# Eleven filler matmuls in TensorE's pauses around the last state sums and the output projection of a Mamba block, in a decoder layer on eight cores

## The chip, the cores and the metric

The kernel runs on the 8 cores of one Trainium2 chip, two cores for each of four batches. The cores do not talk to each other. The metric is the device time of the slowest core, in microseconds (us).

## What is computed

One decoder layer for `x` of 4 x 512 x 128, in fp32: a Mamba block, then two attentions, then a mixture of eight experts, each behind a layer norm and added to `x`.

```python
def step(h, inp):                      # Mamba: 256 channels, 16 states, 512 steps
    dt_t, B_t, C_t, x_t = inp
    dA = jnp.exp(dt_t[..., None] * A)
    dBx = dt_t[..., None] * B_t[:, None, :] * x_t[..., None]
    h = dA * h + dBx
    y_t = jnp.sum(h * C_t[:, None, :], axis=-1)
    return (h, y_t)
...
y = ys.transpose(1, 0, 2) + xc * Dp
y = y * _silu(z)
return jnp.einsum('bld,de->ble', y, W_out)
...
x = x + _L0_attn_ref(_layernorm(x, axis=-1), ...)              # Mamba
x = x + _L0_xattn_ref(_layernorm(x, axis=-1), ctx, ctx, ...)   # self, then cross attention
x = x + _L0_ffn_ref(_layernorm(x, axis=-1), ...)               # 8 experts
```

## The kernel before

Each core holds a whole batch's 512 tokens for the Mamba block (as two chunks of 256 steps; the first half of a core with the early tokens is zeros) and returns 256 of them. Everything stays in SBUF. Instructions are issued by hand: each engine has one written order, and semaphores ("signals", with named steps) connect them. There is no scheduler, so an engine that waits holds back all that is written behind it on that engine.

The scan goes over `order`: chunk 0 and 1, in each eight pairs of states (`PAIRS = 8`), so 16 steps `(c, p)`, the last being `(1, 7)`. For each step:

- ScalarE computes the decays (L598) and half of two diagonal matrices, GpSimd the other half (L469).
- TensorE multiplies these with the inputs into two PSUM banks (`drive`, L1134): banks 0 and 1 or 2 and 3 in turn.
- VectorE scans (`scan`, L818) and then weighs the states with C (`weigh`, L835). C is spread over the partitions by TensorE (`spread_c`, L1142 to L1151) into bank 4, for the last step into bank 0, and for that one it waits until the scan of step `(1, 6)` has read banks 0 and 1.
- The weighed states are summed: some by TensorE into bank 5 with the identity as weights (`sum_states`, L1154 to L1164, which awaits the weighing), some by GpSimd into `ysum` (L487), which TensorE then adds to bank 5 (`add_pool_sum`, L1168 to L1171). VectorE adds the two halves of the last step itself (L916), and `sum_states(1, 7)` awaits that.

When a chunk is summed, VectorE gates bank 5 with silu(z) into `yz` (`gate_y`, L844), and TensorE projects it (`project_out`, L1177 to L1181) into bank 6. For chunk 1 VectorE does the rest of one key split (L859) and two additions for the values (L874) ahead of the gate. After the projection come the residual (L849), the statistics of the layer norm (L771 and L774), the scaling (L779), the turning by TensorE (`turn_xn`, L1049) and the projections for the attention (`project_kv`, L1203 to L1212).

`keep_busy(n, bank)` (L1051 to L1054) exists before: it issues n bf16 matmuls of a 128x512 tile of zeros (`busy`) by itself into a PSUM bank that nobody reads. It is called in several places of TensorE's order, among them 10 at the very start, and `keep_busy(8, 3)` just behind `project_out(1)` (L1259). In the loop (L1228 on) there is no call.

The last stretch of TensorE's order around the change is: `spread_c(1, 7)`, `sum_states(1, 6)`, `add_pool_sum(1)`, `sum_states(1, 7)`, the wait for the values (L1257), `project_out(1)`, `keep_busy(8, 3)`, `turn_xn(1)`, `keep_busy(2, 3)`, `project_kv(1)`.

Of the kernel before, what the change touches and what calls it, by code (L numbers as in the profile page):

```python
# [88 lines left out]
def decoder_kernel(nc, x, ctx_tokens, w_in_d, cw_row, w_xp_d, w_bc_d, w_dt_d, cols_d, rows_d, mats_d, w1_d, w2_d, b2_d, out):  # L89
    ctx = ExitStack()  # L90
    with ctx:
# [154 lines left out]
        order = [(c, p) for c in range(NCH) for p in range(PAIRS)]  # L246
        nxt = lambda c, p, k=1: order[order.index((c, p)) + k] if order.index((c, p)) + k < len(order) else None
# [797 lines left out]
        def _(pe):  # L1045
# [5 lines left out]
            def keep_busy(n, bank):  # L1051

                for _ in range(n):
                    mm(ps[:, bank, :], busy[:, 0:P], busy[:, :], start=True, stop=True)  # L1054
# [54 lines left out]
            def turn_u(c):  # L1109
                pe.wait_ge(dt_sb.sem, dt_sb.at((c, "u")))  # L1110
                pe.wait_ge(bc_split.sem, bc_split.at((c, "rest")))
                for t in range(CT):
                    for d in range(DT):
                        last = tr(ps[:, 7, t * DI + d * P:t * DI + (d + 1) * P], u[:, d, tile(t)])
                ut_ps.by(last, c)

            def drive(c, p):

                k = order.index((c, p))
                for d in diags:  # L1120
                    pe.wait_ge(d.sem, d.at((c, p)))
                pe.wait_ge(ut_sb.sem, ut_sb.at(c))
                if back(c, p, DRIVE_RING):
                    pe.wait_ge(scanned.sem, scanned.at(back(c, p, DRIVE_RING)))
                elif k == 1:

                    pe.wait_ge(xp_sb.sem, xp_sb.at((1, "dt")))
                    pe.wait_ge(bc_split.sem, bc_split.at((1, "rest")))
                else:
                    pe.wait_ge(silu.sem, silu.at("z"))  # L1130
                for d in range(DT):
                    bank = ps[:, DT * (k % DRIVE_RING) + d, :].rearrange("p (n t) -> p n t", n=2)
                    for t in range(CT):
                        last = mm(bank[:, :, tile(t)], uT[:, c, t, tile(d)], diag[:, k % DIAG_RING, 2 * t:2 * t + 2, :].rearrange("p n t -> p (n t)"),  # L1134
                                  start=True, stop=True)
                        if c and t == 0:

                            pe.wait_ge(carry.sem, carry.at(p))
                            mm(bank[:, :, 0:1], ident[:, :], carried[:, p, d, :], start=False, stop=True, skip_group_check=True)
                drive_ps.by(last, (c, p))  # L1140

            def spread_c(c, p):  # L1142
                pe.wait_ge(bc_split.sem, bc_split.at((c, "p2")))
                if c_bank(c, p) != c_bank(0, 0):

                    pe.wait_ge(scanned.sem, scanned.at(back(c, p)))
                elif back(c, p):
                    pe.wait_ge(weighed.sem, weighed.at(back(c, p)))
                for n in range(2):
                    at = N + 2 * p + n  # L1150
                    last = mm(ps[:, c_bank(c, p), chunk(n)], select[:, at:at + 1].to_broadcast([PARTS * 2 * N, P]), bcs[:, c, :], start=True, stop=True)  # L1151
                c_ps.by(last, (c, p))

            def sum_states(c, p):  # L1154
                if not PE_SUMS[c, p]:
                    return
                if p == 0 and c:
                    pe.wait_ge(gated.sem, gated.at(c - 1))
                if (c, p) == order[-1]:
                    pe.wait_ge(weighed.sem, weighed.at("added"))  # L1160
                else:
                    pe.wait_ge(weighed.sem, weighed.at((c, p)))
                for n in PE_SUMS[c, p]:
                    last = mm(two(ps[:, 5, :]), ident[:, :], wy[:, order.index((c, p)) % W_RING, :, n, :], start=(p == 0 and n == 0),  # L1164
                              stop=(p == PAIRS - 1 and n == PE_SUMS[c, p][-1]))
                pe_summed.by(last, (c, p))

            def add_pool_sum(c):  # L1168

                pe.wait_ge(pool_summed.sem, pool_summed.at((c, PAIRS - 2, POOL_SUMS[c, PAIRS - 2][-1])))  # L1170
                mm(two(ps[:, 5, :]), ident[:, :], ysum[:, :, :], start=False, stop=False)  # L1171

            def add_dp(c):
                for d in range(DT):
                    mm(ps[:, 5, chunk(d)], diag_dp[:, d, :], xc[:, c, d, :], start=False, stop=False)

            def project_out(c):  # L1177
                pe.wait_ge(gated.sem, gated.at(c))
                for t in range(CT):
                    for d in range(DT):  # L1180
                        last = mm(ps[:, 6, tile(t)], yz[:, d, tile(t)], w_out[:, d, :], start=(d == 0), stop=(d == DT - 1))  # L1181
                out_ps.by(last, c)

            def turn_xn(c):
                pe.wait_ge(a_xn.sem, a_xn.at((c, CT - 1)))
                for t in range(CT):
                    last = tr(ps[:, 6, 256 + t * P:256 + (t + 1) * P], axn[:, CT * c + t, :])
                axnt_ps.by(last, c)

            def turn_ctx():  # L1190
                pe.wait_ge(ctx_in, 32)
                pe.wait_ge(ut_sb.sem, ut_sb.at(1))
                tr(ps[:, 7, 0:P], ctok[:, 0, :])
                ct_ps.by(tr(ps[:, 7, P:SK], ctok[0:SK - P, 1, :], SK - P), "ct")

            def project_ctx():
                pe.wait_ge(ct_sb.sem, ct_sb.at("ctx4"))
                pe.wait_ge(mats_in, 16)
                proj_ps.by(mm(ps[:, 7, 0:SK], mat("wk2"), ctxT[:, :], start=True, stop=True), "k2")
                mm(ps[:, 7, 256:256 + P], ctxT[:, 0:P], mat("wv2"), start=True, stop=True)  # L1200
                proj_ps.by(mm(ps[:, 7, 256 + P:512], ctx4[:, :, :].rearrange("d c k -> d (c k)"), mat("wv2"), start=True, stop=True), "v2")

            def project_kv(c):  # L1203
                pe.wait_ge(axnt.sem, axnt.at(c))
                if c == 0:
                    pe.wait_ge(ctx_sb.sem, ctx_sb.at("v2"))
                if c:
                    pe.wait_ge(split.sem, split.at(("k0", "rest")))
                    proj_ps.by(mm(ps[:, 0, 0:NQ], mat("wq1"), axnT[:, chunk(c)], start=True, stop=True), "q")
                proj_ps.by(mm(ps[:, 7, 256:512], mat("wk1"), axnT[:, chunk(c)], start=True, stop=True), f"k{c}")  # L1210
                for t in range(CT):
                    last = mm(ps[:, 2 if c else 6, tile(t)], axnT[:, tile(CT * c + t)], mat("wv1"), start=True, stop=True)  # L1212
                proj_ps.by(last, f"v{c}")
# [14 lines left out]
            for s in order:  # L1228
                if nxt(*s):
                    spread_c(*nxt(*s))  # L1230
                if s == (1, 0):
                    sum_states(0, PAIRS - 1)
                if nxt(*s, 3):
                    drive(*nxt(*s, 3))


                if s == (1, 1):
                    sum_states(1, 0)
                if s[1] == PAIRS - 1:
                    add_pool_sum(s[0])  # L1240
                if s not in ((0, PAIRS - 1), (1, 0)):
                    sum_states(*s)
                if s[1] == 3:
                    add_dp(s[0])
                if s == (0, 1):
                    turn_u(1)
                if s == (0, 6):
                    turn_ctx()
                if s == (0, 7):
                    project_ctx()  # L1250
                if s == (1, 1):
                    project_out(0)
                if s == (1, 4):
                    turn_xn(0)
                if s == (1, 5):
                    project_kv(0)
            pe.wait_ge(v_sb.sem, v_sb.at(("v", CT - 1)))  # L1257
            project_out(1)
            keep_busy(8, 3)  # L1259
# [344 lines left out]
```

## Time and profile before

| what | us |
|---|---|
| median of 3 runs | 221.72 |
| lowest and highest | 221.03 and 222.66 |
| the profiled execution's own time | 222.22 |
| span of its slowest core (core 0), first to last instruction | 220.5 |

The profile is of one execution, on all eight cores; its page shows the slowest. Engines are PE (TensorE matmuls), PEld (its weight loads), DVE (VectorE), ACT (ScalarE) and POOL (GpSimd). L1164 is line 1164 of the kernel. An fp32 matmul shows as two records. Ends of matmuls are modelled, and matmuls are pipelined, so the next can start before the recorded end of one. PEclk is the granted TensorE clock as a share of full speed (1.00 is 2.4 GHz, 0.50 is 1.2 GHz); a value between is a mean over a stretch in which it changed. A pause of an engine is given in brackets, with what ended it.

### The profile page before, as it was taken

What the parts mean: (1) busy time and instruction counts of PE and PEld (TensorE: products, weight loads), DVE (VectorE), ACT (ScalarE), POOL (GpSimd) and SP (SyncE); (2) the same over time, 40 slices, a digit from 0 to 9 for tenths busy, and PEclk for the clock granted to TensorE, in tenths of its full rate; (3) what the DMA queues carried; (4) which work ended last, traced back from release to release, by engine and by line L of the source; (5) the groups of instructions that cost most, each with busy time, mean ns of one, the idle gap of its engine ahead of it and who ended that gap; (6) DMA issues with size and microseconds to landing.
All of it is one profiled execution on the core that took longest, in us unless ns stands there. A gap on an engine that the chain in (4) does not pass through costs nothing.

```text
span 220.5 us, 3707 instructions; the slowest of 8 cores (216.6 to 220.5 us)
## 1 busy us (share of the span) xinstructions
PE 196.7 (89%) x1395; PEld 132.8 (60%) x1402; DVE 134.1 (61%) x238; ACT 105.9 (48%) x230; POOL 54.8 (25%) x91
## 2 busy tenths in 40 slices
PE   7299998599989998696899899989899999999994
PEld 2186657367567876333566455654444575899994
DVE  2592598989999799955577986113386244312122
ACT  3313859939736834100488565640352601445350
POOL 6993081167782776420000000000000000000000
PEclk9769999889999999959999999999999999999999
DMA  6846980000000010052300000000000000000000
GB/s 99 226 161 183 309 268 9 1 0 0 0 0 3 21 43 3 3 57 38 33 4 3 1 4 0 4 0 3 0 3 3 1 3 0 3 0 3 0 0 24
DMA packets 5545, 8.37 MB, mean 38 GB/s; under 512 B 2247, under 2 KB 4889, under 8 KB 5145
## 3 DMA queue, kind: packets, MB, share of 16 engines
q1 hardware_dynamic: 5529, 8.15, 15.1%
q8 instruction: 11, 0.18, 0.3%
q14 instruction: 5, 0.04, 0.1%
HBM read 6.88 MB, written 0.13 MB: 32 GB/s over the span
## 4 chain that ended last, share of the span: by engine, by line
PE 64%; DVE 25%; issue 4%; DMA 4%; ACT 1%; SPq 1%; DVEq 0%; ACTq 0%
DVE hs L818 10%; PE ps L1517 7%; PE ps L1510 6%; PE ps L1134 6%; PE ps L1054 5%; PE ps L1069 4%; DVE wy L835 4%; DMA w_in<-in_w_in 4%; PE ps L1164 3%; PE ps L1348 3%; DVE negm L940 3%; PE ps L1279 3%; PE ps L1334 2%; PE ps L1305 2%; PE ps L1357 2%
## 5 line engine op out<-in xcount | busy, mean ns | idle before, releaser
L818 DVE TENSOR_TENSOR_SCAN hs<-dA,ps 128x1024 f32<-128x1024 f32 x16 | 36.4, 2279 | 3.5 <-PE ps L1134 3.5
L1134 PE MATMUL ps<-diag,uT 128*128 128x256 f32 x128 | 36.1, 409 | 1.2 <-issue 1.0
L598 ACT ACTIVATE dA<-dts,a_neg 128x255 f32<-128x255 f32 x64 | 27.0, 496 | 2.6 <-DVE hs L818 2.6
L1134 PEld LDWEIGHTS ps<-diag,uT 128*128 128x128 f32 x128 | 22.9, 199 | 5.3 <-issue 2.6
L487 POOL TENSOR_TENSOR ysum<-ysum,wy 128x512 f32<-128x512 f32 x16 | 20.3, 1272 | 10.5 <-DVE wy L835 9.9
L1054 PE MATMUL ps<-busy 128*128 128x512 bf16 x75 | 21.1, 405 | 1.7 <-DVE dA L765 1.2
L940 DVE TENSOR_REDUCE negm<-ps 128x1 f32<-128x384 f32 (+1 forms) x32 | 18.6, 618 | 4.1 <-PE ps L1306 3.9
L747 ACT ACTIVATE wy<-ps,cols 128x256 f32<-128x256 f32 x32 | 13.1, 469 | 13.0 <-PE ps L1517 11.3
L711 ACT ACTIVATE hs<-ps 128x896 f32<-128x896 f32 x16 | 14.7, 917 | 9.3 <-PE ps L1336 9.2
L835 DVE TENSOR_TENSOR wy<-hs,ps 128x1024 f32<-128x1024 f32 x16 | 19.1, 1197 | 0.0
L1517 PEld LDWEIGHTS ps<-w,wy 128*128 128x128 f32 x128 | 16.3, 192 | 0.8 <-issue 0.2
L1040 DVE SCALAR_TENSOR_TENSOR w_conv<-ps,wte,w_conv 128x128 f32<-128x128 f32 x16 | 4.9, 346 | 19.2 <-PE ps L1517 19.2
L1517 PE MATMUL ps<-w,wy 128*128 128x128 f32 x128 | 16.5, 276 | 0.0
L1510 PE MATMUL ps<-w_conv,w 128*128 128x256 f32 x64 | 16.1, 382 | 0.0
L469 POOL TENSOR_TENSOR diag<-ident,bt 128x256 f32<-128x256 f32 x16 | 10.2, 644 | 20.3 <-DVE wy L835 9.7
L1164 PE MATMUL ps<-wy,ident 128*128 128x512 f32 x22 | 13.0, 685 | 1.7 <-DVE wy L835 1.7
L1054 PEld LDWEIGHTS ps<-busy 128*128 128x128 bf16 x82 | 8.0, 104 | 9.0 <-issue 2.6
L1510 PEld LDWEIGHTS ps<-w_conv,w 128*128 128x128 f32 x64 | 11.2, 191 | 1.1
L1151 PE MATMUL ps<-bcs,select 96*128 96x256 bf16 x32 | 6.2, 276 | 6.0 <-DVE wy L835 6.0
L614 ACT ACTIVATE diag<-ident,bt 128x128 f32<-128x128 f32 x32 | 10.9, 391 | 0.1
L1069 PE MATMUL ps<-xnT,w_conv 128*128 128x256 f32 x32 | 9.1, 451 | 1.9 <-DVE w_conv L886 1.9
L1305 PE MATMUL ps<-k_stack,q_stack 89*128 89x384 bf16 (+1 forms) x32 | 10.3, 357 | 0.4 <-DVE negm L940 0.2
(227 smaller groups left out, 321.8 us busy)
## 6 DMA issues: line engine op xcount, KB each, us to landing
w<-in_w SPq DMA_DIRECT2D x2, 2048.0 KB
mats<-in_mats SPq DMA_DIRECT2D x1, 1028.0 KB, 8.8
k_stack<-parts_k SPq DMA_DIRECT2D x11, 64.0 KB
hs<-in_cw SPq DMA_DIRECT2D x1, 512.0 KB, 6.5
k_stack<-parts_k SPq DMA_DIRECT2D x9, 38.5 KB
x_tok<-in_x SPq DMA_DIRECT2D x2, 128.0 KB, 3.7
w_in<-in_w_in SPq DMA_DIRECT2D x1, 256.0 KB, 7.8
rows<-in_rows SPq DMA_DIRECT2D x1, 196.0 KB, 8.7
```

The lines of the kernel that those rows point to most:

```text
L487: pool_summed.by(pool.tensor_tensor(ysum[:, :, :], so_far, new, ALU.add), (c, p, n))
L598: last = nc.scalar.activation(dA[:, order.index((c, p)) % DA_RING, d, n, 1:CH], dts[:, c, d, 1:CH], ACT.Exp, scale=a_neg[:, d, 2 * p + n:2 ...
L818: last = nc.vector.tensor_tensor_scan(hs[:, p, :, :, :].rearrange("p d n t -> p (d n t)"), dA[:, k % DA_RING, :, :, :].rearrange("p d n t ...
L835: weighed.by(nc.vector.tensor_tensor(wy[:, k % W_RING, :, :, :].rearrange("p d n t -> p d (n t)"), hs[:, p, :, :, :].rearrange("p d n t -> ...
L940: s_max.by(nc.vector.tensor_reduce(negm[:, h // GH, i, h % GH:h % GH + 1], ps[:, n % MAX_RING, 0:CH + P * (i + 1)].unsqueeze(1), AX.X, ALU ...
L1054: mm(ps[:, bank, :], busy[:, 0:P], busy[:, :], start=True, stop=True)
L1069: last = mm(ps[:, c, chunk(d)], w_conv[:, k, tile(d)], xnT[:, c * CH + k:c * CH + k + CH], start=(k == 0), stop=(k == CONV - 1))
L1134: last = mm(bank[:, :, tile(t)], uT[:, c, t, tile(d)], diag[:, k % DIAG_RING, 2 * t:2 * t + 2, :].rearrange("p n t -> p (n t)"), start=Tru ...
L1164: last = mm(two(ps[:, 5, :]), ident[:, :], wy[:, order.index((c, p)) % W_RING, :, n, :], start=(p == 0 and n == 0), stop=(p == PAIRS - 1 a ...
L1305: mm(ps[:, n % MAX_RING, 0:w], q_stack[0:KMAX, h, tile(i)], k_stack[0:KMAX, h, 0:w], start=True, stop=False)
L1510: up_ps.by(mm(ps[:, n // 2 % 4, chunk(n % 2)], w1[:, e, tile(f)], fxnT[:, :], start=True, stop=True), (e, f))
L1517: last = mm(ps[:, 4 + e % 2, tile(t)], h1[:, (e * FC + f) % H1_RING, tile(t)], w2[:, e, f, :], start=(f == 0), stop=(f == FC - 1))
```

## The change

Three calls of `keep_busy` are added to TensorE's order, into bank 1: six fillers behind the last `spread_c`, two between `sum_states(1, 6)` and `add_pool_sum(1)`, and three between `sum_states(1, 7)` and the wait ahead of `project_out(1)`. Nothing else changes.

```diff
--- before.py
+++ after.py
@@ -1228,6 +1228,8 @@
             for s in order:
                 if nxt(*s):
                     spread_c(*nxt(*s))
+                    if nxt(*s) == order[-1]:
+                        keep_busy(6, 1)
                 if s == (1, 0):
                     sum_states(0, PAIRS - 1)
                 if nxt(*s, 3):
@@ -1237,6 +1239,8 @@
                 if s == (1, 1):
                     sum_states(1, 0)
                 if s[1] == PAIRS - 1:
+                    if s == order[-1]:
+                        keep_busy(2, 1)
                     add_pool_sum(s[0])
                 if s not in ((0, PAIRS - 1), (1, 0)):
                     sum_states(*s)
@@ -1254,6 +1258,7 @@
                     turn_xn(0)
                 if s == (1, 5):
                     project_kv(0)
+            keep_busy(3, 1)
             pe.wait_ge(v_sb.sem, v_sb.at(("v", CT - 1)))
             project_out(1)
             keep_busy(8, 3)
```

## Rows read from the trace of the kernel before

**Rows 1.** Spans and mean granted TensorE clock of all cores.

```profile
core 0: 220.5 us, clock 0.961
core 1: 217.8 us, clock 0.969
core 2: 219.6 us, clock 0.969
core 3: 216.6 us, clock 0.976
core 4: 216.9 us, clock 0.976
core 5: 219.9 us, clock 0.969
core 6: 218.4 us, clock 0.977
core 7: 218.0 us, clock 0.967
```

**Rows 2.** Chain that ended last, core 0: start us, us, what.

```profile
94.15 2.08 PE ps L1164 x2
96.23 1.71 PE ps L1171 x2
97.93 1.72 PE ps L1164 x2
...
100.51 1.14 PE ps L1181 x8
```

**Rows 3.** Timeline of PE, core 0: start, length, line, operation [idle before].

```profile
92.03 0.39 PE L1151 MATMUL ps<-bcs,select 96*128 96x256 bf16 x2
94.15 2.08 PE L1164 MATMUL ps<-wy,ident 128*128 128x512 f32 x2 [1.74 <-DVE wy L835]
```

**Rows 4.** Busy time by stretch, core 0: engines (x count), PEclk, DMA, GB/s.

```profile
93.00:93.50 0.50, 0.00 (x0) 0.00 (x0) 0.50 (x1) 0.00 (x0) 0.48 (x1) 0.74 0.00 0
...
100.00:100.50 0.50, 0.00 (x0) 0.02 (x1) 0.50 (x2) 0.00 (x0) 0.00 (x0) 0.93 0.00 0
```

**Rows 5.** Timeline of PE, core 6, the same stretch.

```profile
94.18 1.12 PE L1164 MATMUL ps<-wy,ident 128*128 128x512 f32 x2 [1.74 <-DVE wy L835]
95.53 1.12 PE L1171 MATMUL ps<-ysum,ident 128*128 128x512 f32 x2 [0.23 <-POOL ysum L487]
96.49 1.02 PE L1164 MATMUL ps<-wy,ident 128*128 128x512 f32 x2
98.39 1.13 PE L1181 MATMUL ps<-mats,yz 128*128 128x128 f32 x8 [0.88 <-DVE yz L844]
```

**Rows 6.** Busy time by stretch, core 6, columns as in rows 4.

```profile
94.10:98.40 4.30, 3.12 (x7) 1.01 (x7) 3.53 (x8) 0.00 (x0) 1.27 (x1) 1.00 0.60 60
98.40:104.00 5.60, 4.66 (x24) 2.88 (x26) 2.23 (x9) 1.06 (x4) 0.00 (x0) 1.00 0.45 55
```

**Rows 7.** Fillers: all of core 0 (min/median/max ns), its first ten, eight of core 1.

```profile
L1054 PEld LDWEIGHTS ps<-busy x82: 95/98/181, 1.2 to 186.5; 128*128 128x128 bf16 x82
L1054 PE MATMUL ps<-busy x75: 376/379/634, 1.2 to 186.8; 128*128 128x512 bf16 x75
...
1.19 3.95 PE L1054 MATMUL ps<-busy 128*128 128x512 bf16 x10 [1.19 <-DVE dA L765]
...
98.78 1.89 PE L1054 MATMUL ps<-busy 128*128 128x512 bf16 x8
```

**Rows 8.** Timeline of PE, core 5: first sum and projection.

```profile
94.58 2.08 PE L1164 MATMUL ps<-wy,ident 128*128 128x512 f32 x2 [1.74 <-DVE wy L835]
...
99.91 1.13 PE L1181 MATMUL ps<-mats,yz 128*128 128x128 f32 x8 [0.88 <-DVE yz L844]
```

**Rows 9.** Timeline of PE, core 2: first sum and projection.

```profile
94.37 2.08 PE L1164 MATMUL ps<-wy,ident 128*128 128x512 f32 x2 [1.74 <-DVE wy L835]
...
99.67 1.13 PE L1181 MATMUL ps<-mats,yz 128*128 128x128 f32 x8 [0.88 <-DVE yz L844]
```

## The prediction

> **What bounds the kernel now.** I read the spans of the eight cores first [rows 1], because the time is that of the slowest: core 0 has 220.5 us, cores 5 and 2 follow with 219.9 and 219.6, core 6 has 218.4, the rest at most 218.0. No engine is the bound of the whole; what counts is which wait ends last in the stretch that the diff touches. So the chain of waits of core 0 comes next [rows 2]. From 94.15 to 101.65 it is one string: three sums on TensorE (L1164 for pair 6, L1171 for GpSimd's part, L1164 for the last pair), the gate on VectorE in the gap before 100.51, the output projection (L1181). Nothing runs beside them that the chain needs. The three sums are alike, 512 columns of fp32 against the identity, and each holds the chain for 1.71 us or more.
>
> The timeline of TensorE around them [rows 3] shows a pause of 1.74 us ahead of the first sum: the C of the last pair has been spread, and the weighing of pair 6 is awaited. The clock by half microseconds [rows 4] says what happened in that pause: the granted clock is 0.74 over 93.0 to 93.5, so it fell from full (2.4 GHz) to half (1.2 GHz) there, and it is back between 100.0 and 100.5 (0.93), after all three sums. The fall lies just ahead of the string, the return behind its last sum, and the sums run at half clock throughout.
>
> Core 6 is the control. Same program, same pause of 1.74 us, but there the clock reads 1.00 all through the sums and the projection [rows 5, 6]. Its three sums start at 94.18, 95.53 and 96.49, and the projection at 98.39: 98.39 - 94.18 = 4.21 us from first sum to projection, against 100.51 - 94.15 = 6.36 on core 0 [rows 2, 5]. The fall costs core 0 6.36 - 4.21 = 2.15 us.
>
> Behind the projection everything is rigid. Span less projection start gives 220.5 - 100.51 = 119.99 on core 0, 218.4 - 98.39 = 120.01 on core 6 [rows 1, 2, 5]. What is won before the projection comes out at the end in full, and whatever else the attention waits for (the key parts, whose DMAs are issued behind the gate) moves with it, or binds no more on core 6, which is already there, than on core 0.
>
> **The change, part by part.** Nothing is removed or moved; eleven matmuls of bf16 zeros, 128x512, with their weight loads are added, in three places. No semaphore is given or awaited by them, and bank 1 is free: the scan that read it is awaited by the spread of C just ahead.
>
> Price of one: eight such fillers behind core 1's projection lie in 1.89 us, and one lasts 0.379 by its record (median), so they start (1.89 - 0.379)/7 = 0.216 us apart at full clock [rows 7]. The recorded end of a matmul is later than the next one's start: on core 6 the second sum ends by record at 95.53 + 1.12 = 96.65, and the third starts at 96.49 [rows 5], so work can follow 0.16 before a recorded end.
>
> The Trainium skill (TensorE: Matmul & The Clock Gate, Part 3, The mechanism) has a weight load run under a matmul in flight only where their row groups differ, and a filler takes all rows. By that rule a filler would cost 0.216 + 0.098, its load being 0.098 [rows 7], the two between the sums would overrun by 0.24 us, and the sum below would be 220.7. The trace says otherwise here: 82 loads of 0.098 fit beside matmuls that start 0.216 apart, so I go by the row.
>
> Six fillers ahead of the first sum: the spread of C ends at 92.03 + 0.39 = 92.42 by record, so they can start at 92.26 and take 6 x 0.216 = 1.30, until 93.56. The sum waits for VectorE until 94.15 [rows 3]. Cost nothing, cover the pause, 0.59 us to spare.
>
> Two between first sum and GpSimd's part: at full clock (core 6's times) the first sum ends at 94.18 + 1.12 - 0.16 = 95.14, two fillers take until 95.57, and GpSimd lets the next sum start at 95.53 [rows 5]. Cost 0.04 us at full clock. At half clock there is no pause to hide in on core 0: the sums there follow one another at once [rows 2].
>
> Three ahead of the projection: last sum ends at 96.49 + 1.02 - 0.16 = 97.35, fillers until 98.00, the projection waits for the gate until 98.39 [rows 5]. Cost nothing, 0.39 to spare.
>
> Gain: from below nothing (core 6 has none to get), from above 2.15 (core 0). I take the full cure on each core: first sum + 4.21 + 0.04, as on core 6. The reason is that on core 6 the clock held through the same pause without any filler, and 1.30 of the 1.74 us is now filled on every core; what is left of the pauses in the string is 0.59 and 0.39 us, and behind the projection core 6 read 1.00 too [rows 6].
>
> Core by core, sum start + 4.25 + rest:
> core 0: 94.15 + 4.25 + 119.99 = 218.4;
> core 5: 94.58 + 4.25 + (219.9 - 99.91 = 119.99) = 218.8 [rows 1, 8];
> core 2: 94.37 + 4.25 + (219.6 - 99.67 = 119.93) = 218.6 [rows 1, 9];
> core 6: 218.4, as before; the others, at most 218.0 now, can only shorten.
> So the slowest core becomes core 5, and the span falls by 220.5 - 218.8 = 1.7 us, less than core 0 alone wins: core 5 has a shorter fall to lose (99.91 - 94.58 = 5.33, so 1.08).
>
> **How it stands to the time.** The profiled execution took 222.22 us, 1.72 outside its span of 220.5; less 1.7 gives 220.5. The median of the three runs is 221.72, 0.5 lower; less 1.7 gives 220.0, and less core 5's 1.08, if such a core was the slowest in them (219.9 + 1.72 = 221.6), 220.6. I say 220.4 us. It lies nearer the first and third, since without the fall the slowest core's time no longer depends on how long the fall is, and the late starters among the cores set it each time.
>
> **The rivals.**
> *More is won.* In a run whose slowest core has the long fall, and whose other cores start the sums early, all of 2.15 shows: 221.72 - 2.15 = 219.6, or less by chance of the start. For it: core 0, the slowest here, has the long fall. Against it: core 6 without a fall and core 5 with a short one stand at 218.4 and 218.8 afterwards and cap it.
>
> *Nothing comes of it.* The clock holds in the first pause and falls in a later one instead, say around the projection: at half clock the projection's 1.14 us grows by nearly as much, and its eight fillers delay the turning of x behind them by up to 8 x 0.18 (0.395 - 0.216 each). That eats the 1.7, and the time stays at 221.7 to 222.2. Against it: core 6 passes those pauses at 1.00 [rows 6].
>
> *Slower.* The clock falls in the first pause all the same, because matmuls on zeros do not keep it. Then the two fillers between the sums lie on the path, as these sums are back to back at half clock [rows 2], and the three ahead of the projection outgrow their pause. A filler while the clock was low or rising took (3.95 - 0.379)/9 = 0.40 us at the kernel's start [rows 7]. Two cost 0.80; three take 1.2 in a pause of 100.51 - 97.93 - 1.72 = 0.86, so 0.34 more. That is 1.14 us on core 0: 222.22 + 1.14 = 223.4. If the clock is gone before the first filler, six take 2.4 in 1.89 us (92.26 to 94.15), 0.5 more: 223.9. It decides at the first sum: the clock must still be full at 94.15. Against it: core 6, where it was so with no filler at all.
>
> **How the numbers follow.** Forecast as above 0.78 (219.5 to 221.3 by the two references and the gain of 1.08 to 2.15); more than that 0.10; nothing 0.07; slower 0.05. The range 219.4 to 221.5 leaves out a part of the first rival, most of the second and the third, under 2 in 10. About 1% (2.2 us) is what a measurement of this kernel can tell from no change, and the forecast gain of 1.3 lies inside it. Faster by over 1% (below 219.5): 0.12, the first rival and the edge of the forecast. Within 1%: 0.85, holding the forecast, nothing, and the slower case at 223.4 to 223.9. Slower by over 1%: 0.03, only if a second fall comes on top of that.
>
> **What would show it.** In the new profile the granted clock should read 1.00 from 92 to 104 us on all cores, the three sums should start about 0.96 to 1.4 us apart, and the projection 4.2 to 4.3 us behind the first sum on each core, with 120.0 us from there to the end. If a core still reads 0.50 during the sums, the cure failed; if the distance is well over 4.25 at full clock, the fillers overrun their pauses; if a low stretch appears behind the projection, the fall has moved. It is wrong as a whole if all of this holds and the slowest core is still above 219.5 us of span, because its sums start later than 94.6.

## The result and the profile after

| | before | after |
|---|---|---|
| median, us (10 runs each) | 222.00 | 220.78 |
| lowest and highest, us | 221.03 and 222.66 | 220.30 and 221.28 |
| ratio, 95% interval | | 0.9949 (0.9933 to 0.9965) |
| profiled execution: time, span of the slowest core, us | 222.22, 220.5 | 220.30, 218.5 |

The kernel is 0.51% faster, 1.1 us by the ratio: a small gain, clear of noise, within 1%. The slowest core of the profiled execution is now core 5. The spans and mean clocks after, to be held against [rows 1]:

```profile
core 0: 216.5 us, clock 0.984
...
core 4: 213.0 us, clock 1.000
core 5: 218.5 us, clock 0.977
```

The chain that ended last, on core 5 (start, length, what), answers to [rows 2]:

```profile
94.36 1.13 PE ps L1164 x2
95.48 0.43 PE ps L1054 x2
95.92 0.92 PE ps L1171 x2
96.83 0.87 PE ps L1164 x2
...
97.73 0.70 DVE yz L844
...
98.57 1.14 PE ps L1181 x8
```

The same string of work, but the later two sums hold it for 0.92 and 0.87 us where they held it for 1.71 and 1.72. TensorE's timeline on the same core, with the fillers in it (L1054), answers to [rows 3, 5]:

```profile
92.23 0.38 PE L1151 MATMUL ps<-bcs,select 96*128 96x256 bf16 x2
92.46 1.46 PE L1054 MATMUL ps<-busy 128*128 128x512 bf16 x6
94.36 1.13 PE L1164 MATMUL ps<-wy,ident 128*128 128x512 f32 x2 [0.44 <-DVE wy L835]
95.32 0.59 PE L1054 MATMUL ps<-busy 128*128 128x512 bf16 x2
95.75 1.08 PE L1171 MATMUL ps<-ysum,ident 128*128 128x512 f32 x2
96.67 1.02 PE L1164 MATMUL ps<-wy,ident 128*128 128x512 f32 x2
97.53 0.81 PE L1054 MATMUL ps<-busy 128*128 128x512 bf16 x3
98.57 1.13 PE L1181 MATMUL ps<-mats,yz 128*128 128x128 f32 x8 [0.23 <-DVE yz L844]
```

And the granted clock by stretch on that core (columns as in rows 4), before the first sum, over the string, and behind the projection:

```profile
92.20:94.40 2.20, 1.76 (x11) 0.75 (x10) 2.20 (x3) 0.27 (x1) 1.42 (x3) 1.00 0.11 30
94.40:98.60 4.20, 3.97 (x12) 1.48 (x12) 3.43 (x7) 0.00 (x0) 1.25 (x1) 1.00 0.61 61
98.60:104.00 5.40, 4.50 (x24) 2.71 (x25) 2.21 (x9) 0.88 (x4) 0.00 (x0) 1.00 0.45 53
```

Three things are to be seen. The pause of 1.74 us ahead of the first sum is down to 0.44 and is still ended by VectorE's weighing, so the six fillers delay nothing. The clock is 1.00 throughout, as it is from 86 to 104 us on every core. And the projection starts 98.57 - 94.36 = 4.21 us behind the first sum, as on core 6 of the kernel before [rows 5]; read in the same way from the other seven cores it is 4.21 on each, where before it was 4.21 to 6.36.

### The profile page after: what moved, and what is told of

Its sections match the earlier page's. It is cut to its first block, busy times and chain, and to the rows that moved or that the text cites. A ratio compares the mean times of both kernels' runs of the same rounds, so it can differ in the third digit from the quotient of the medians.

```text
span 218.5 us, 3736 instructions; the slowest of 8 cores (213.0 to 218.5 us)
## 1 busy us (share of the span) xinstructions
PE 197.8 (90%) x1413; PEld 133.4 (61%) x1413; DVE 135.2 (62%) x238; ACT 105.9 (48%) x230; POOL 54.8 (25%) x91
## 4 chain that ended last, share of the span: by engine, by line
PE 61%; DVE 22%; ACT 8%; issue 4%; DMA 3%; SPq 1%; DVEq 0%; ACTq 0%
DVE hs L818 8%; PE ps L1522 7%; PE ps L1515 6%; PE ps L1054 5%; PE ps L1069 4%; ACT dA L598 4%; PE ps L1134 4%; DMA w_in<-in_w_in 3%; DVE wy L835 3%; PE ps L1353 3%; DVE negm L940 3%; PE ps L1284 3%; PE ps L1164 2%; PE ps L1339 2%; PE ps L1310 2%
## 5 line engine op out<-in xcount | busy, mean ns | idle before, releaser
L1054 PE MATMUL ps<-busy 128*128 128x512 bf16 x93 | 26.2, 406 | 1.2 <-DVE dA L765 1.2
L1054 PEld LDWEIGHTS ps<-busy 128*128 128x128 bf16 x93 | 9.1, 103 | 10.8 <-issue 3.7
L1069 PE MATMUL ps<-xnT,w_conv 128*128 128x256 f32 x32 | 9.7, 477 | 3.0 <-DVE w_conv L886 3.0
L1164 PE MATMUL ps<-wy,ident 128*128 128x512 f32 x22 | 11.5, 613 | 0.4 <-DVE wy L835 0.4
L1069 PEld LDWEIGHTS ps<-xnT,w_conv 128*128 128x128 f32 x32 | 7.8, 247 | 4.8 <-issue 3.2
```

The costliest lines, as they stand in the source:

```text
L1069: last = mm(ps[:, c, chunk(d)], w_conv[:, k, tile(d)], xnT[:, c * CH + k:c * CH + k + CH], start=(k == 0), stop=(k == CONV - 1))
```

## The experiments

The theory: the clock falls in the one long pause ahead of the first sum, on some cores in some executions; fillers there hold it; what a core gains is the time its fall would have cost; and the slowest core decides. Rivals: all three places are needed; fillers cost more than they look; something else sets the projection's start. Experiments 1, 2, 3 and 5 ran on one chip, 4 and 6 on another, each with the kernel before beside them. Diffs are against the changed kernel.

**1. Six fillers alone.**

```diff
                 if s[1] == PAIRS - 1:
-                    if s == order[-1]:
-                        keep_busy(2, 1)
                     add_pool_sum(s[0])
...
-            keep_busy(3, 1)
             pe.wait_ge(v_sb.sem, v_sb.at(("v", CT - 1)))
```

> Only the six fillers ahead of the first sum; the two and the three are left out. Theory: the six do all the work, because the pause of 1.74 us is the one in which the clock falls, and core 6 of the kernel before passed the two later pauses at 1.00 with nothing in them. Then the granted clock reads 1.00 during the sums on all cores, the projection starts 4.2 us behind the first sum as it does with all eleven, and the ratio to the kernel before is 0.995 (0.993 to 0.997). Rival: the two later pauses need filling too; then some cores read 0.50 in the sums or around the projection, the distance there is 4.6 to 6.4 us, and the ratio is 0.997 to 1.000.

Measured: ratio to the kernel before 0.9923 (0.9901 to 0.9945), and 4.21 us from first sum to projection on all eight cores. TensorE's timeline of its slowest core:

```profile
93.99 1.12 PE L1164 MATMUL ps<-wy,ident 128*128 128x512 f32 x2 [0.44 <-DVE wy L835]
95.34 1.12 PE L1171 MATMUL ps<-ysum,ident 128*128 128x512 f32 x2 [0.23 <-POOL ysum L487]
...
98.20 1.13 PE L1181 MATMUL ps<-mats,yz 128*128 128x128 f32 x8 [0.88 <-DVE yz L844]
```

98.20 - 93.99 = 4.21 with the two later pauses (0.23 and 0.88) open. The rival falls: the five later fillers win nothing. The ratio lies a little below the expected 0.993 to 0.997. Whether six are better than eleven can't be told, as the intervals overlap and in the profiles the string takes the same 4.21.

**2. The five later ones alone.**

```diff
                     spread_c(*nxt(*s))
-                    if nxt(*s) == order[-1]:
-                        keep_busy(6, 1)
```

> Only the two and the three; the six ahead of the first sum are left out. Theory: the clock falls in the unfilled pause as before, the first sum runs at half clock, GpSimd's part is ready when it ends, and so the two fillers lie on the path (0.80 to 0.86 us) and the three outgrow their pause (0.3 to 0.4 us): 6.4 + 1.1 = 7.5 us from first sum to projection on a core with the long fall, 1.1 more on such a core than in the kernel before, ratio 1.000 to 1.006. Rival: the five bring the clock back sooner, as TensorE then has no pause between its sums; the distance is 4.3 to 5.4 us on every core, the long falls of 6.4 are gone, and the ratio is 0.995 to 0.999.

Measured: 1.0021 (1.0002 to 1.0041). From first sum to projection, three cores took 7.08, 5.84 and 5.71 us (cores 4, 6 and 7), the other five 4.21. Core 4, TensorE's timeline:

```profile
91.56 2.08 PE L1164 MATMUL ps<-wy,ident 128*128 128x512 f32 x2 [1.74 <-DVE wy L835]
93.86 0.63 PE L1054 MATMUL ps<-busy 128*128 128x512 bf16 x1 [0.22 <-issue]
94.28 1.91 PE L1171 MATMUL ps<-ysum,ident 128*128 128x512 f32 x2
...
97.61 0.81 PE L1054 MATMUL ps<-busy 128*128 128x512 bf16 x3
98.64 1.13 PE L1181 MATMUL ps<-mats,yz 128*128 128x128 f32 x8 [0.23 <-DVE yz L844]
```

Core 4's clock ahead of the first sum and over the string (columns as in rows 4):

```profile
89.90:91.50 1.60, 0.00 (x0) 0.00 (x0) 1.60 (x3) 0.00 (x0) 0.98 (x1) 0.74 0.16 41
91.50:97.00 5.50, 5.22 (x7) 2.31 (x9) 2.66 (x6) 0.00 (x0) 1.27 (x1) 0.50 0.47 48
97.00:99.00 2.00, 1.77 (x8) 0.58 (x6) 1.16 (x3) 0.00 (x0) 0.00 (x0) 0.87 0.00 0
```

For comparison, the start of GpSimd's part in the kernel before, in the same view of its core 0 (first sum at 94.15):

```profile
96.02 1.91 PE L1171 MATMUL ps<-ysum,ident 128*128 128x512 f32 x2
```

Core 1 of the same execution:

```profile
93.99 1.12 PE L1164 MATMUL ps<-wy,ident 128*128 128x512 f32 x2 [1.74 <-DVE wy L835]
...
98.20 1.13 PE L1181 MATMUL ps<-mats,yz 128*128 128x128 f32 x8 [0.23 <-DVE yz L844]
```

On core 4 the clock falls in the open pause (0.74 over it, 0.50 behind it), and GpSimd's part starts 94.28 - 91.56 = 2.72 us behind the first sum instead of 96.02 - 94.15 = 1.87. The 0.85 between them is the two fillers at 0.43 each (one of their records is missing): they are on the path, as the slower rival of the prediction had it. Where the clock falls, these two do harm: 7.08 us against 6.36 on core 0 of the kernel before. Nor do they bring the clock back in time for the second sum, which takes 1.91, 1.39 and 1.25 us on cores 4, 6 and 7 against 1.08 where the clock is full. Core 1 has the same pause of 1.74 us and no fall. So the pause does not always bring the fall: in this execution on three cores of eight, in that of the kernel before on seven. What decides it for a core was not tried.

**3. Twelve in place of six.**

```diff
                     if nxt(*s) == order[-1]:
-                        keep_busy(6, 1)
+                        keep_busy(12, 1)
```

> All three places, but twelve fillers in the first instead of six. Theory of the price: 0.216 us each, with about 0.6 us to spare for the first six, so twelve take 2.59 us in 1.9 us of pause, the first sum starts 0.7 us later behind the spread of C (2.8 us after its start instead of 2.1), of which GpSimd's part gives some back; the projection comes 0.5 to 0.6 us later, and the ratio to the kernel before is 0.9975 (0.9955 to 0.999). Rival: with their weight loads unhidden they cost 0.31 us each, 3.8 us in all, the first sum is 1.9 us late, and the ratio is over 1.001. Other rival: fillers cost nothing because something else sets the first sum; ratio 0.995.

Measured: 0.9953 (0.9935 to 0.9971). Core 1, its slowest:

```profile
92.22 0.38 PE L1151 MATMUL ps<-bcs,select 96*128 96x256 bf16 x2
92.44 2.75 PE L1054 MATMUL ps<-busy 128*128 128x512 bf16 x12
95.03 1.02 PE L1164 MATMUL ps<-wy,ident 128*128 128x512 f32 x2
...
96.32 1.02 PE L1171 MATMUL ps<-ysum,ident 128*128 128x512 f32 x2
...
99.08 1.13 PE L1181 MATMUL ps<-mats,yz 128*128 128x128 f32 x8 [0.23 <-DVE yz L844]
```

The twelve start (2.75 - 0.379)/11 = 0.216 us apart, and the first sum waits for nothing but them: it starts 95.03 - 92.22 = 2.81 us behind the spread of C, 0.68 more than the 94.36 - 92.23 = 2.13 with six. GpSimd's part gives some back (96.32 - 95.03 = 1.29 instead of 1.39). In all the projection comes 99.08 - 92.22 = 6.86 behind the spread, 0.52 more than 6.34. In the trace, price and slack are as worked out; the rival with unhidden loads asked for 1.9 us and falls. The ratio is just below the expected 0.9955 to 0.999 and near the 0.995 of the other rival, by which fillers cost nothing; the delay of 0.52 us in the trace speaks against it. The expected ratio fits the changed kernel's 0.9949 with that delay added; on this chip the nearest kernel, that of experiment 1, stood at 0.9923. Beside experiment 1 on the same chip the ratio is 0.0030 higher, 0.67 us, with overlapping intervals.

**4. Three alone, ahead of the first sum.** Everything else of the change is left out.

```diff
                     if nxt(*s) == order[-1]:
-                        keep_busy(6, 1)
+                        keep_busy(3, 1)
...
-                    if s == order[-1]:
-                        keep_busy(2, 1)
...
-            keep_busy(3, 1)
```

> Only three fillers, all ahead of the first sum; the two and the three behind it are left out. Theory: what counts is that the one long pause is cut: three take 0.65 us and leave about 1.1 us, as long as the pauses of 0.9 to 1.05 us ahead of the spreads of C that every core passed at full clock; the projection starts 4.2 us behind the first sum on all cores and the ratio is that of six, 0.992 to 0.995. Rival: three are too few; some cores read 0.50 during the sums, the distance there is 5.1 us or more, and the ratio is 0.996 to 1.000.

Measured: 0.9928 (0.9911 to 0.9944), 4.21 us from first sum to projection on all eight cores. Core 3, its slowest:

```profile
94.59 1.12 PE L1164 MATMUL ps<-wy,ident 128*128 128x512 f32 x2 [1.09 <-DVE wy L835]
...
98.80 1.13 PE L1181 MATMUL ps<-mats,yz 128*128 128x128 f32 x8 [0.88 <-DVE yz L844]
```

A pause of 1.09 us stays open, and on no core did the clock fall ahead of the sums in this execution. Three of the eleven give the whole gain that can be measured.

**5. The same cure in the first scans.** In the profile after, the spread that is left between the cores (213.0 to 218.5 us) comes from ahead of the sums, where other pauses of TensorE are followed by low clock. One is 2.48 us long, behind the third input product.

```diff
             project_b(1)
             drive(*order[2])
+            keep_busy(9, 7)
             for s in order:
```

> The changed kernel with nine more fillers (bank 7, free there) in the pause of 2.48 us that TensorE has behind its third input product, at 37 to 43 us; the changed profile shows the clock at half just behind that pause on seven of eight cores, the input product after it at 3.34 us instead of 1.96, and VectorE's fourth scan waiting 0.66 us. Theory: the same cure works there, the product takes 1.96 us on all cores and 0.7 us comes off: ratio to the kernel before 0.9915 (0.989 to 0.994). Rival: the wait of the scan is set by ScalarE's decays and not by TensorE, and the ratio stays at 0.995.

Measured: 0.9904 (0.9875 to 0.9934). In the profile of the changed kernel the product takes 3.20 to 3.42 us on six cores and 1.96 on cores 3 and 4, so six of eight and not seven. The pause and the product behind it, in the changed kernel (core 5), TensorE and then VectorE's fourth scan:

```profile
42.28 0.38 PE L1151 MATMUL ps<-bcs,select 96*128 96x256 bf16 x2 [2.48 <-DVE wy L835]
42.66 3.34 PE L1134 MATMUL ps<-diag,uT 128*128 128x256 f32 x8
...
42.05 2.28 DVE L818 TENSOR_TENSOR_SCAN hs<-dA,ps 128x1024 f32<-128x1024 f32 x1
...
46.11 2.29 DVE L818 TENSOR_TENSOR_SCAN hs<-dA,ps 128x1024 f32<-128x1024 f32 x1 [0.66 <-ACT dA L598]
```

The same scan on core 0 of the changed kernel:

```profile
44.10 2.29 DVE L818 TENSOR_TENSOR_SCAN hs<-dA,ps 128x1024 f32<-128x1024 f32 x1 [0.58 <-PE ps L1134]
```

And with the nine fillers (core 7), with the decays of ScalarE that end nearest to that scan:

```profile
39.35 2.11 PE L1054 MATMUL ps<-busy 128*128 128x512 bf16 x9
...
42.22 1.97 PE L1134 MATMUL ps<-diag,uT 128*128 128x256 f32 x8
...
41.76 2.28 DVE L818 TENSOR_TENSOR_SCAN hs<-dA,ps 128x1024 f32<-128x1024 f32 x1
...
45.07 2.28 DVE L818 TENSOR_TENSOR_SCAN hs<-dA,ps 128x1024 f32<-128x1024 f32 x1
...
44.07 1.70 ACT L598 ACTIVATE dA<-dts,a_neg 128x255 f32<-128x255 f32 x4
```

The scans start 45.07 - 41.76 = 3.31 us apart instead of 46.11 - 42.05 = 4.06. On core 5 the profile names ScalarE's decays as what ended the wait of 0.66 us. That can't be: with the nine fillers the same decays end only at 44.07 + 1.70 = 45.77, and the scan is under way from 45.07. So the scan does not wait for them; they ended by chance close to its start. What it waited for is the slow product, 42.66 + 3.34 = 46.00, which the profile itself names on cores 0, 1, 2 and 6. With the nine fillers the product takes 1.96 or 1.97 us and the two scans start 3.30 or 3.31 apart on all eight cores. The rival falls. By the times alone the gain is not clear of noise here: the interval touches that of the changed kernel, which was not measured beside it. Experiment 6 has that comparison.

**6. The start, and both together.** Twelve fillers in front of the convolution, without and with the nine of experiment 5.

```diff
                 xnt_ps.by(last, c)
+                keep_busy(8 if c else 4, 4)
             for c in chunks:
```

> The changed kernel with twelve more fillers at its start: four behind the first turning of x, eight behind the second. In the profiles so far the cores differ by up to 5.5 us in the start of the first sum, and the clock is at half for 3.4 to 6.9 us at about 8 to 15 us, in the convolution, on most cores. Theory: this fall comes of the two pauses of TensorE in front of the convolution; with them filled the 16 products of the convolution take 6.8 us (first to last start) on every core instead of up to 9.7, and the slowest core gains 1.5 to 2.5 us: ratio to the kernel before 0.986 (0.982 to 0.991). Rival: the slowest core is late because its weights land late (the convolution starts at 8.4 to 10.6 us), which fillers do not change, and cores with early weights are pushed back by up to 1 us; ratio 0.993 to 0.996.

> The changed kernel with the twelve fillers at the start and the nine behind the third input product together. Theory: the falls are separate and the gains add: 0.7 us from the scans on top of what the start gives, ratio 0.983 (0.978 to 0.988), clock 1.00 from the convolution to the end. Rival: the fall at the start is not cured, and the ratio is that of the scans alone, 0.990.

Measured: 0.9845 (0.9829 to 0.9861) for the start, 0.9811 (0.9795 to 0.9827) with both. The convolution on the slowest core of the changed kernel (core 5), then its clock from there on:

```profile
10.57 9.73 PE L1069 MATMUL ps<-xnT,w_conv 128*128 128x256 f32 x32 [3.00 <-DVE w_conv L886]
...
10.50:20.50 10.00, 9.93 (x33) 8.17 (x34) 6.89 (x7) 1.95 (x4) 7.98 (x6) 0.74 0.41 125
```

With the twelve, on its slowest core (core 2):

```profile
9.45 2.63 PE L1054 MATMUL ps<-busy 128*128 128x512 bf16 x8
9.69 0.37 ACT L559 COPY xnT<-ps 128x256 f32<-128x256 f32 x1 [1.70 <-PE ps L1049]
11.91 7.08 PE L1070 MATMUL ps<-xnT,w_conv 128*128 128x256 f32 x32
...
7.00:11.80 4.80, 4.63 (x16) 2.27 (x17) 4.31 (x10) 2.16 (x4) 4.28 (x10) 0.64 0.95 317
11.80:20.00 8.20, 8.20 (x37) 6.71 (x36) 5.62 (x3) 1.68 (x4) 6.73 (x5) 1.00 0.13 38
```

The convolution runs at full clock, 7.08 us instead of 9.73, and ends at 18.99 instead of 20.30 though it starts 1.34 later. On all eight cores it takes 7.08 to 7.15 us, where it took 7.15 to 9.73. The size is as expected; the mechanism is only half so. On this core the fillers did not prevent the fall: the clock is 0.64 ahead of the convolution (a pause of 2.23 us in front of the first turning is left open), and the fillers themselves run partly at half clock (eight in 2.63 us). What they do is bring the clock back before the work that counts. On four cores the first four fillers took 1.67 to 1.91 us, on the other four 1.03. And part of the rival came true: on core 2 the turned x is ready at 9.69 + 0.37 = 10.06, the convolution waits for the fillers until 11.91, and the full clock pays for that. The gains add, 0.9845 - 0.9811 = 0.0034 or 0.76 us from the scans on top, and with both the clock reads 1.00 from 11.9 to 210 us on all eight cores. The kernel with both beats the two kernels compared here.

## Why the prediction was right

**The mechanism.** Its main steps stand: fall in the long pause, sums at half clock, cure by filling that pause, a rigid rest. The rest from projection to end is 218.5 - 98.57 = 119.93 us on core 5, against 119.99 in the sum; on core 1 it is 120.36, on the others 119.92 to 119.97. By experiment 2, without the six the fall comes back; by experiments 1 and 4, six or three in that place are enough. The count over all profiles leaves little to chance: with the pause open the three sums met a fallen clock on ten of sixteen cores (kernel before, experiment 2), with fillers in it on none of 56 (the changed kernel and the other six runs). That is shown. What makes the clock of one core fall and of another hold in the same pause stays open.

**The size.** The sum had 218.8 us for the span of core 5, and 218.5 was measured on that core: its first sum started at 94.36 instead of 94.58 [rows 8], the string took 4.21 instead of 4.25, and the rest 0.06 less. Forecast 220.4 us, 1.3 below the median then known; measured 220.78, 1.22 below the median of ten runs, 1.1 by the ratio. What counts is the slowest of the eight cores: core 0 alone would have promised 2.15. Core by core the sum did not come out. It had 218.4, 218.6 and 218.4 for cores 0, 2 and 6, and 216.5, 216.9 and 215.8 were measured, as their first sums started at 92.36, 92.76 and 91.67 instead of 94.15, 94.37 and 94.18. When a core reaches its sums differs from one execution to the next, and the sum took it from a single one. That the slowest core was core 5, as the sum had it, and at nearly the same start, is luck: in the ten runs the slowest core's span was 218.5 to 219.5, and it was core 5, 7, 2, 6, 3 or 1.

**Term by term.** Six fillers: 1.90 us from first to next (92.46 to 94.36), 0.44 of it a recorded pause; nothing lost. Two fillers: forecast 0.04 late, and GpSimd's part did start 95.75 - 94.36 = 1.39 behind the first sum against 1.35 on core 6 [rows 5]; but the last sum followed after 0.92 instead of 0.96, so the cost was nothing. Three fillers: 0.23 us of recorded pause left; nothing lost.

**Weight loads.** The Trainium skill (TensorE: Matmul & The Clock Gate, Part 3, The mechanism) lets a weight load overlap a running matmul only where their row groups differ, and by that a filler's load would add to its matmul. Experiment 3 disagrees: twelve fillers with their loads start 0.216 us apart. The same section also allows a load into a background weight buffer under a running matmul, and with that the rows agree. The prediction put 220.7 us on this case; by its own rows it is 220.4 + 0.24 - 0.04 = 220.6.

**The rivals.** *Slower* had the right place, and experiment 2 shows it at work: where the clock falls, the two fillers lie on the path. Its price was mis-sized. It said 0.80 for the two and 0.34 for the three, 7.5 us in all; on core 4 it was 7.08. The two cost 0.85, but the clock was back by the three (0.87 over 97.0 to 99.0), which then took 0.81 by their record, as in the changed kernel, and fitted. *Nothing comes of it* did not occur: on all cores the clock is 1.00 behind the projection too, up to 104 us. *More is won* occurred in none of the ten runs (lowest 220.30).

**What was not foreseen.** The prediction took the fall for a property of the kernel with core 6 as an exception. Experiment 2 shows it to be a matter of core and execution. That did no harm here: with seven or three cores fallen, the slowest of eight was late in either case (221.68 us with five fillers, 222.22 before, in the profiled executions). Nor did it ask how few fillers do: by experiments 1 and 4, eight of the eleven win nothing that can be measured.

## What to carry to other kernels

Look for pauses of TensorE with the granted clock beside them, and price the fall by the work right behind it: here 1.7 us of pause cost up to 2.15 us of sums. Put fillers only where the engine waits for another in any case, count them at their full-clock spacing against that wait, and keep them out of places that are a wait only as long as the clock is full, for there they lengthen the path when it falls. With several cores, work out the gain for each and take the slowest after, not the best.

## What the runs showed of the hardware

The clock need not be cold for long to be costly, nor need a pause be long. A pause of 1.74 us brought a fall on seven cores of eight in one execution and on three in another, whose program is the same up to that pause; with 1.09 us left open it fell on none of eight. A fall cost 0.93 to 2.15 us in the kernel before. The Trainium skill (TensorE: Matmul & The Clock Gate, A second HAM failure mode) tells of a kernel whose clock swings between its two levels because TensorE often idles for a moment between groups of matmuls. These rows agree in part: the clock fell in a short pause, but the pauses of 0.87 to 1.05 us ahead of it were passed at full clock, and what they add was not tried.

Fillers of zeros hold the clock (no fall ahead of the sums on 56 cores), and they also bring it back: eight of them, partly at half clock, took 2.63 us ahead of the convolution, which then ran at 1.00.

The cores of one chip differ by up to 5.5 us in one execution of one program (213.0 to 218.5 us), and most of that lies in the start, where the convolution began between 8.4 and 10.6 us, met the clock at different levels and took 7.15 to 9.73 us: it ended 4.79 us later on core 5 than on core 4.
